# Another order of steps in the first chunk and at a chunk's last transposes, ids loaded in pieces among the reads of packed rows, and the first tile's tail on two queues, in a DLRM tower on one core

## The chip, the core and the metric

The kernel runs on one core of one Trainium2 chip. The metric is the device time of one execution in microseconds (us), and of several runs the median.

## What is computed

A batch of 2048 samples has 27 table lookups each, of rows of 128 floats. All pairs of the 27 rows of a sample are multiplied (351 inner products), 16 dense values are appended, and a small MLP follows.

```python
e = jnp.stack([tbl_0[ids[:, 0]], ..., tbl_26[ids[:, 26]]], axis=1)     # (2048, 27, 128)
xactions = jnp.einsum('bfd,bgd->bfg', e, e)
z = xactions[:, _TRIL_I, _TRIL_J]                                      # 351 pairs
h = jnp.concatenate([z, dense_ctx], axis=1)                            # 367 columns
h = jnp.maximum(h @ W_top1 + b_top1, 0.0)                              # 512
h = jnp.maximum(h @ W_top2 + b_top2, 0.0)                              # 256
y = h @ W_top3
```

Eighteen tables have up to 125000 rows; nine have 1000 or 1250 rows. Everything is float32.

## The kernel before

The batch is cut into 8 chunks of 256 samples, each of two tiles of 128. A chunk goes through these stages.

*Gathers.* GpSimd issues 36 indirect DMAs a chunk, 18 tables by 2 tiles, each of 128 rows. They come in five groups a tile (4, 4, 4, 4, 2). A group waits until ScalarE has copied its ids (`ids_now`), which it does right after it has copied out the group's transposes of the chunk before.

*Selects.* The nine small tables lie in SBUF, each value split in a high and a low part. For a chunk VectorE compares the ids of a table, spread over the partitions (`ids_rep`), with row numbers and so makes one-hots, in 18 sets with a ring of three. TensorE multiplies them with the tables (`select`, tiles `ps_s`), ScalarE copies the result into `feats`. `ids_rep` is loaded by SyncE in three pieces of 384 KB, each of three tables; a piece may come when the one-hots of its tables of the chunk before have been made.

*Turns.* TensorE transposes the gathered rows group by group into `ps_t` (`turn0` and `turn1`, for tile 0 and tile 1), ScalarE copies them into `feats`.

*Products.* Sixteen products a chunk multiply four times four samples' features with themselves into `ps_g`. ScalarE copies the even ones out to `z`, VectorE the odd ones. Among its copies VectorE makes the first three one-hot sets of the next chunk, after the products in `ONE_HOT_AFTER`.

*Packing.* SyncE stores `z` to HBM (`z_dram`, four DMAs), waits for them, and reads back only the pairs that are needed, packed with the pairs along the partitions, with 13 reads of `packed`: 4 for each of three parts of the rows (`load_spans`) and one more (`load_rest`). All of these go on SyncE's one queue.

*MLP.* `layer1`, `layer2` and `layer3` of a chunk run on TensorE in the next chunk, among its products. The lists `STEPS_0` (first chunk), `STEPS` (the chunks of the loop) and `STEPS_LAST` set the order of the steps on TensorE, ScalarE and VectorE. In `STEPS` the first half of layer 1 stands behind the third group of `turn1`.

*The last chunk.* Its MLP is done tile by tile behind the last products (`last1`, `last2`, `last3`). Tile 0's z is stored and read by SyncE alone; the stores and reads of tile 1 are shared out to SyncE, ScalarE (`store_last_part`, `load_last_part`) and GpSimd. ScalarE issues its four reads of tile 1 before it takes the activations of tile 0 in `last_relu1(0)`.

The whole order is written by hand, with semaphores between the engines.

Of the kernel before, what the change touches and what calls it, by code (L numbers as in the profile page):

```python
# [88 lines left out]
def sets_through(i):  # L89
# [5 lines left out]
STEPS_0 = [("select", 0), ("turn0", 0), ("select", 1), ("turn0", 1), ("select", 2), ("turn0", 2), ("select", 3),  # L95
           ("turn0", 3), ("select", 4), ("turn0", 4), ("select", 5), ("turn1", 0), ("select", 6), ("turn1", 1),
           ("select", 7), ("select", 8), ("turn1", 2)] + PRODUCTS[0:4] + [("turn1", 3)] + PRODUCTS[4:8] + [
           ("turn1", 4)] + PRODUCTS[8:]

STEPS = [("select", 0), ("select", 1), ("turn0", 0), ("select", 2), ("turn0", 1), ("select", 3), ("turn0", 2),  # L100
         ("select", 4), ("turn0", 3), ("select", 5), ("turn0", 4), ("select", 6), ("turn1", 0), ("select", 7),
         ("turn1", 1), ("select", 8), ("turn1", 2), ("layer1", 0), ("turn1", 3)] + PRODUCTS[0:2] + [
         ("layer1", 1)] + PRODUCTS[2:5] + [("layer2", 0)] + PRODUCTS[5:8] + [("turn1", 4)] + PRODUCTS[8:12] + [
         ("layer3", 0)] + PRODUCTS[12:]

STEPS_LAST = STEPS + [("last1", 0), ("last2", 0), ("last3", 0), ("last1", 1), ("last2", 1), ("last3", 1)]

assert NT <= 5 and NS % SET_RING == 0 and all(ROWS[f] % RP == 0 for f in SELECTED)
assert N_SELECTED % IDS_PIECE == 0
# [12 lines left out]
ONE_HOT_AFTER = [3, 9, 15]  # L122
# [7 lines left out]
def dlrm_program(nc, ids_gathered, ids_selected, tables, dense_t, w1, b1, w2, b2, w3, y):  # L130
    with ExitStack() as ctx:
# [92 lines left out]
        z_last_by_pool = sem("z_last_by_pool")  # L224
        last_ready = [[sem(f"last_ready{j}_{c}") for c in range(KC)] for j in range(TILES)]
        last_by_pool = sem("last_by_pool")
# [42 lines left out]
        def _(sp):  # L269
            def load_ids_rep(k):  # L270
                for q in range(N_SELECTED // IDS_PIECE):
                    i = q * IDS_PIECE
                    sp.wait_ge(one_hot_made, NS * (k - 1) + sets_through(i + IDS_PIECE - 1))
                    src = ids_selected[i:i + IDS_PIECE, bass.ds(k * CHUNK, CHUNK)]
                    sp.dma_start(ids_rep[:, i:i + IDS_PIECE, :], src.partition_broadcast(P)
                                 ).then_inc(ids_rep_loaded[q], 16)

            def pack(k):
# [8 lines left out]
                sp.wait_ge(z_stored, 16 * QUAD * (k + 1))  # L287
                for c in range(KC):
                    for s in range(QUAD):
                        load_spans(sp, packed, 0, z_dram, c, s, packed_ready)  # L290
                load_rest(sp, packed, slice(0, CHUNK), z_dram, packed_ready)
# [14 lines left out]
            load_ids_rep(1)  # L306
            pack(0)
            with sp.Fori(1, CHUNKS - 1) as k:
                load_ids_rep(k + 1)
                pack(k)  # L310
            last = CHUNKS - 1
            for j in range(TILES):
# [6 lines left out]
                sp.wait_ge(z_by_dve, BANKS // 2 * last + BANKS_TILE // 2 * (j + 1))  # L319
                if j == 0:  # L320
                    for s in range(QUAD):
                        store_z(sp, z_last[j], z_half[j], s, z_last_stored[j])
                    sp.wait_ge(z_last_stored[j], 16 * QUAD)
                    for c in range(KC):
                        for s in range(QUAD):
                            load_spans(sp, packed_last, j * TILE, z_last[j], c, s, last_ready[j][c])
                else:
                    store_z(sp, z_last[j], z_half[j], 0, z_last_stored[j])
                    store_z(sp, z_last[j], z_half[j], 1, z_last_stored[j])
                    sp.wait_ge(z_last_stored[j], 16 * 3)  # L330
                    sp.wait_ge(z_last_by_pool, 16)
                    for s in range(QUAD):
# [442 lines left out]
```

## Time and profile before

| | |
|---|---|
| median of 3 runs | 430.13 us (428.69 to 433.1) |
| profiled execution | 431.18 us, of which the span of the trace is 429.3 us |
| TensorE busy | 375.5 us, 87% of the span |
| GpSimd busy (issue of gathers) | 282.6 us, 66% |
| VectorE busy | 235.2 us, 55% |
| ScalarE busy | 187.4 us, 44% |
| mean granted clock of TensorE | 0.96 |

The profile is of one execution; its own time is 1.05 us over the median. Busy shares are means over the span: the first chunk and a half and the part behind the last products look different from the middle.

### The profile page before, as it was taken

The numbers are of one execution on the slowest core, as the hardware profiler recorded it, in microseconds if no ns is written. First come the engines' busy times: TensorE is split into PE (matmuls) and PEld (weight loads), VectorE is DVE, ScalarE is ACT, GpSimd is POOL, SyncE is SP. The second block draws the span as 40 slices with busy tenths as digits, with TensorE's granted clock in tenths as the row PEclk, the third lists the DMA queues.
The fourth block names the chain that finished last, engine by engine and source line by source line (L and its number), as shares of the span: only waits on it lengthen the run. The fifth ranks groups of instructions, "written<-read, shape, count | busy, mean of one in ns | idle before, by whom it ended". The sixth has DMA issues, their size and how long they took to land.

```text
span 429.3 us, 8292 instructions
## 1 busy us (share of the span) xinstructions
PE 375.5 (87%) x2993; PEld 359.3 (84%) x2993; DVE 235.2 (55%) x247; ACT 187.4 (44%) x347; POOL 282.6 (66%) x308
## 2 busy tenths in 40 slices
PE   3567789941999999999999999999999999999756
PEld 3566789941989998999899999999899989999656
DVE  6477638930148913793359624981489137932201
ACT  7465253630424652366236633565246533662211
POOL 6777777777777777777777777777777777300020
PEclk9888899995999999999999999999999999999969
DMA  8995223334214367332524473449533963200220
GB/s 221 255 225 135 66 77 115 87 76 144 58 49 120 80 82 143 110 91 76 145 70 118 90 110 87 124 90 84 122 122 90 92 117 110 71 7 2 60 43 1
DMA packets 35630, 42.54 MB, mean 99 GB/s; under 512 B 19668, under 2 KB 28557, under 8 KB 35616
## 3 DMA queue, kind: packets, MB, share of 16 engines
q1 hardware_dynamic: 25699, 23.17, 27.3%
q0 software_dynamic: 9376, 19.04, 16.3%
q10 hardware_dynamic: 540, 0.15, 0.2%
q8 instruction: 9, 0.15, 0.1%
q14 instruction: 6, 0.04, 0.0%
HBM read 36.57 MB, written 5.76 MB: 99 GB/s over the span
## 4 chain that ended last, share of the span: by engine, by line
PE 73%; POOL 7%; DMA 6%; issue 5%; DVE 3%; SPq 3%; ACT 2%; ACTq 1%; DVEq 0%; POOLq 0%
PE ps_g L419 22%; PE ps_s L388 14%; PE ps_s L390 13%; PE ps_m L431 9%; POOL gathered L355 7%; PE ps_t L400 6%; PE ps_m L439 6%; DMA gathered<-tbl_dram,ids_now 5%; DVE one_hot L656 2%; SPq L259 2%; ACT feats L546 2%; PE ps_m L447 1%; DMA z_last<-z 1%; PE ps_s L481 1%; ACTq L259 1%
## 5 line engine op out<-in xcount | busy, mean ns | idle before, releaser
L355 POOL DMA_INDIRECT gathered<-tbl_dram,ids_now x288 | 278.0, 965 | 89.4 <-issue 83.2
L656 DVE TENSOR_TENSOR one_hot<-ids_rep,ps_r 125x1280 fp32r<-125x1280 int32 (+1 forms) x144 | 178.8, 1300 | 12.3 <-PE ps_s L390 10.8
L388 PE MATMUL ps_s<-one_hot,table_hi 125*128 125x256 f32 x624 | 163.4, 298 | 9.0 <-DVE table_lo L718 3.2
L390 PE MATMUL ps_s<-one_hot,table_lo 125*128 125x256 f32 x624 | 156.6, 287 | 0.0
L388 PEld LDWEIGHTS ps_s<-one_hot,table_hi 125*128 125x128 f32 x624 | 122.2, 196 | 11.9 <-issue 6.3
L390 PEld LDWEIGHTS ps_s<-one_hot,table_lo 125*128 125x128 f32 x624 | 122.4, 196 | 0.0
L541 DVE COPY z<-ps_g 108x416 f32<-108x416 f32 x64 | 37.8, 590 | 137.9 <-PE ps_g L419 137.5
L419 PE MATMUL ps_g<-feats 128*108 128x104 f32 x1024 | 104.5, 259 | 6.4 <-ACT feats L546 6.4
L419 PEld LDWEIGHTS ps_g<-feats 128*108 128x108 f32 x1024 | 101.4, 175 | 9.5 <-ACT feats L546 8.0
L546 ACT ACTIVATE feats<-ps_t 128x512 f32<-128x512 f32 (+1 forms) x80 | 92.4, 1156 | 24.8 <-PE ps_t L400 24.8
L546 ACT ACTIVATE feats<-ps_s 128x256 f32<-128x256 f32 x72 | 50.1, 695 | 84.2 <-PE ps_s L390 79.6
L546 ACT ACTIVATE z<-ps_g 108x416 f32<-108x416 f32 x64 | 33.3, 520 | 79.2 <-PE ps_g L419 79.1
L400 PE MATMUL ps_t<-ident,gathered 128*128 128x128 f32 x288 | 46.0, 278 | 24.3 <-DMA gathered<-tbl_dram,ids_now 24.3
L400 PEld LDWEIGHTS ps_t<-ident,gathered 128*128 128x128 f32 x288 | 34.3, 143 | 26.7 <-issue 15.0
L431 PE MATMUL ps_m<-packed,w_sb 128*128 128x256 f32 (+1 forms) x168 | 39.9, 387 | 0.0
L431 PEld LDWEIGHTS ps_m<-packed,w_sb 128*128 128x128 f32 (+1 forms) x168 | 31.6, 195 | 4.1
L439 PE MATMUL ps_m<-h,w_sb 128*128 128x256 f32 x112 | 25.5, 380 | 0.0
L246 POOL DMA_DIRECT2D z_last<-z x1 | 0.6, 575 | 36.7 <-DVE z L541 36.7
L583 ACT ACTIVATE h<-ps_m,b_sb 128x256 f32<-128x256 f32 x28 | 11.8, 471 | 26.6 <-PE ps_m L431 26.6
L439 PEld LDWEIGHTS ps_m<-h,w_sb 128*128 128x128 f32 x112 | 20.7, 190 | 2.5
L573 ACT ACTIVATE ids_now<-ids_all 128x4 int32 (+3 forms) x80 | 18.4, 241 | 1.0 <-DMA ids_all<-ids_gathered_dram 1.0
L666 DVE TENSOR_SCALAR h<-ps_m,b_sb 128x256 f32<-128x256 f32 x14 | 6.1, 480 | 17.7 <-PE ps_m L439 17.7
(44 smaller groups left out, 83.2 us busy)
## 6 DMA issues: line engine op xcount, KB each, us to landing
ids_rep<-ids_selected_dram SPq DMA_DIRECT2D x21, 384.0 KB, 11.9
z_dram<-z SPq DMA_DIRECT2D x28, 175.5 KB
gathered<-tbl_dram,ids_now POOLq DMA_INDIRECT x288, 2.5
table_raw<-tbl_dram SPq DMA_DIRECT2D x6, 448.0 KB
table_raw<-tbl_dram SPq DMA_DIRECT2D x3, 560.0 KB
packed<-z_dram SPq DMA_DIRECT2D x56, 29.2 KB
packed<-z_dram SPq DMA_DIRECT2D x28, 26.0 KB
z_last<-z SPq DMA_DIRECT2D x6, 87.8 KB
```

Source lines behind the costliest of these rows:

```text
L259: eng.dma_start(to[0:SPAN * (r1 - r0), c, at + s * nu:at + (s + 1) * nu], spans).then_inc(done, 16)
L355: pool.indirect_dma_start(gathered[:, j, s, :], None, tables[GATHERED[s]], bass.IndirectOffsetOnAxis(ids_now[:, j, s:s + 1], 0),).then_inc ...
L388: pe.matmul(ps_s[:, i % 2, 0:CHUNK], table_hi[:, rows, :], picks, start=(first + b == 0), stop=False)
L390: mm = pe.matmul(ps_s[:, i % 2, 0:CHUNK], table_lo[:, rows, :], picks, start=False, stop=(first + b == BLOCKS[i] - 1))
L400: mm = pe.transpose(ps_t[:, s, :], gathered[:, j, first + s, :], ident[:])
L419: mm = pe.matmul(out, four.rearrange("p s f -> p (s f)"), four[:, :, 1:NF], start=True, stop=True)
L431: mm = pe.matmul(ps_m[:, n, :], w1_sb[0:KROWS[c], c, out * P:(out + 1) * P], packed[0:KROWS[c], c, :], start=(c == 0), stop=(c == KC - 1))
L439: mm = pe.matmul(ps_m[:, n, :], w2_sb[:, c, n * P:(n + 1) * P], h1[:, c, :], start=(c == 0), stop=(c == N1 - 1))
L541: copy(to[0:MS, :, :, u0:u0 + BANK_QUADS].rearrange("p s g u -> p (s g) u"), src).then_inc(done, 1)
L546: return act.activation(dst, src, ACT.Copy)
L573: act.activation(ids_now[:, j, first:first + n], ids_all[:, bass.ds((k * TILES + j) * NG + first, n)], ACT.Copy).then_inc(ids_staged, 1)
L656: dve.tensor_tensor(one_hot[:, at % SET_RING, 0:n * CHUNK].rearrange("p (b s) -> p b s", b=n), ids_rep[0:RP, i, :].unsqueeze(1).broadcast_ ...
```

## The change

In the first chunk the selects run one ahead of the transposes, as they do already in the others. In the loop the last transposes of a chunk (`("turn1", 4)`) stand directly behind layer 2, ahead of products 5 to 7; in the last chunk `layer3` and then the transposes stand between products 7 and 8. The second and third one-hot set of the next chunk are made after products 8 and 13 instead of 9 and 15. SyncE reads the rest first, and then after each part's four reads it issues one piece of the ids for the chunk after the next; before, the three pieces were issued together ahead of a chunk's packing. In the last chunk tile 0's z is stored and read by SyncE and GpSimd together.

```diff
-STEPS_0 = [("select", 0), ("turn0", 0), ("select", 1), ("turn0", 1), ("select", 2), ("turn0", 2), ("select", 3),
...
+STEPS_0 = [("select", 0), ("select", 1), ("turn0", 0), ("select", 2), ("turn0", 1), ("select", 3), ("turn0", 2),
...
+STEPS = SELECTS + [("turn1", 4)] + PRODUCTS[5:12] + [("layer3", 0)] + PRODUCTS[12:]
+
+STEPS_LAST = SELECTS + PRODUCTS[5:8] + [("layer3", 0), ("turn1", 4)] + PRODUCTS[8:] + [
+              ("last1", 0), ("last2", 0), ("last3", 0), ("last1", 1), ("last2", 1), ("last3", 1)]
...
-ONE_HOT_AFTER = [3, 9, 15]
+LAST_BY_POOL = [[0, 4, 2], [0, 0, 4]]
+
+ONE_HOT_AFTER = [3, 8, 13]
...
                 sp.wait_ge(z_stored, 16 * QUAD * (k + 1))
+                load_rest(sp, packed, slice(0, CHUNK), z_dram, packed_ready)
                 for c in range(KC):
                     for s in range(QUAD):
                         load_spans(sp, packed, 0, z_dram, c, s, packed_ready)
-                load_rest(sp, packed, slice(0, CHUNK), z_dram, packed_ready)
+                    if more:
+
+                        load_ids_rep(k + 2, c)
...
-            load_ids_rep(1)
-            pack(0)
-            with sp.Fori(1, CHUNKS - 1) as k:
-                load_ids_rep(k + 1)
-                pack(k)
+            for q in range(N_SELECTED // IDS_PIECE):
+                load_ids_rep(1, q)
+            pack(0, True)
+            with sp.Fori(1, CHUNKS - 2) as k:
+                pack(k, True)
+            pack(CHUNKS - 2, False)
...
+                store_z(sp, z_last[j], z_half[j], 0, z_last_stored[j])
+                store_z(sp, z_last[j], z_half[j], 1, z_last_stored[j])
+                sp.wait_ge(z_last_stored[j], 16 * (2 + j))
+                sp.wait_ge(z_last_by_pool[j], 16 * (2 - j))
+                load_rest(sp, packed_last, cols, z_last[j], last_ready[j][REST])
+                for s in range(QUAD):
+                    load_spans(sp, packed_last, j * TILE, z_last[j], 0, s, last_ready[j][0])
                 if j == 0:
-                    for s in range(QUAD):
-                        store_z(sp, z_last[j], z_half[j], s, z_last_stored[j])
-                    sp.wait_ge(z_last_stored[j], 16 * QUAD)
-                    for c in range(KC):
-                        for s in range(QUAD):
-                            load_spans(sp, packed_last, j * TILE, z_last[j], c, s, last_ready[j][c])
...
+                    load_spans(sp, packed_last, j * TILE, z_last[j], REST, 0, last_ready[j][REST])
+                    load_spans(sp, packed_last, j * TILE, z_last[j], REST, 1, last_ready[j][REST])
...
+            for j in range(TILES):
+                pool.wait_ge(z_by_act, BANKS // 2 * (CHUNKS - 1) + BANKS_TILE // 2 * (j + 1))
+                pool.wait_ge(z_by_dve, BANKS // 2 * (CHUNKS - 1) + BANKS_TILE // 2 * (j + 1))
+                if j == 0:
+                    store_z(pool, z_last[j], z_half[j], 2, z_last_by_pool[j])
+                store_z(pool, z_last[j], z_half[j], 3, z_last_by_pool[j])
+                pool.wait_ge(z_last_stored[j], 16 * (2 + j))
+                pool.wait_ge(z_last_by_pool[j], 16 * (2 - j))
+                if j == 0:
+                    for s in range(QUAD):
+                        load_spans(pool, packed_last, j * TILE, z_last[j], 1, s, last_by_pool[j][1])
+                for s in range(2 if j == 0 else 0, QUAD):
+                    load_spans(pool, packed_last, j * TILE, z_last[j], REST, s, last_by_pool[j][REST])
```

SyncE's queue in one turn of the loop before the change (the stores of z are `z_dram<-z`, their reads `packed<-z_dram`):

```order
38 L275 DMA ids_rep<-ids_selected_dram 128x3x256
...
41 L275 DMA ids_rep<-ids_selected_dram 128x3x256
...
44 L275 DMA ids_rep<-ids_selected_dram 128x3x256
...
51 L246 DMA z_dram<-z 27x1664 x4
52 L287 REGISTER_ALU
53 L259 DMA packed<-z_dram 117x1x64 x8
54 L259 DMA packed<-z_dram 104x1x64 x4
55 L263 DMA packed<-z_dram 13x4x64
```

And after it:

```order
46 L250 DMA z_dram<-z 27x1664 x4
47 L290 REGISTER_ALU
48 L267 DMA packed<-z_dram 13x4x64
49 L263 DMA packed<-z_dram 117x1x64 x4
50 L276 ISA
51 L278 ISA
52 L278 DMA ids_rep<-ids_selected_dram 128x3x256
53 L263 DMA packed<-z_dram 117x1x64 x4
...
56 L278 DMA ids_rep<-ids_selected_dram 128x3x256
57 L263 DMA packed<-z_dram 104x1x64 x4
...
60 L278 DMA ids_rep<-ids_selected_dram 128x3x256
```

The first piece of ids moved from ahead of the chunk's stores to between the first and the second four reads, the second to between the second and the third four, the third behind them.

SyncE's queue in the last chunk before the change (`z_last` is z of one tile in HBM, `packed_last` its packed rows):

```order
60 L246 DMA z_last<-z 27x832 x4
61 L259 DMA packed_last<-z_last 117x1x32 x8
62 L259 DMA packed_last<-z_last 104x1x32 x4
63 L263 DMA packed_last<-z_last 13x4x32
64 L252 DMA packed_last<-dense_t_dram 11x128
65 L252 DMA packed_last<-dense_t_dram 5x128
66 L246 DMA z_last<-z 27x832 x2
67 L259 DMA packed_last<-z_last 117x1x32 x4
```

And after it:

```order
71 L250 DMA z_last<-z 27x832 x2
72 L267 DMA packed_last<-z_last 13x4x32
73 L263 DMA packed_last<-z_last 117x1x32 x4
74 L263 DMA packed_last<-z_last 104x1x32 x2
75 L256 DMA packed_last<-dense_t_dram 11x128
76 L256 DMA packed_last<-dense_t_dram 5x128
77 L250 DMA z_last<-z 27x832 x2
```

Two stores and six reads of tile 0 have left SyncE's queue between its first stores and tile 1's. They are on GpSimd's queue, behind its last gathers:

```order
35 L357 DMA gathered<-tbl_dram,ids_now 128x128 x36
36 L250 DMA z_last<-z 27x832 x2
37 L263 DMA packed_last<-z_last 117x1x32 x4
38 L263 DMA packed_last<-z_last 104x1x32 x2
39 L250 DMA z_last<-z 27x832
40 L263 DMA packed_last<-z_last 104x1x32 x4
```

Its last two rows, of tile 1, were there before.

## Rows read from the trace of the kernel before

**Rows 1.** The page, parts 1 and 5: busy time; groups with busy, mean, idle before.

```profile
PE 375.5 (87%) x2993; PEld 359.3 (84%) x2993; DVE 235.2 (55%) x247; ACT 187.4 (44%) x347; POOL 282.6 (66%) x308
...
L355 POOL DMA_INDIRECT gathered<-tbl_dram,ids_now x288 | 278.0, 965 | 89.4 <-issue 83.2
...
gathered<-tbl_dram,ids_now POOLq DMA_INDIRECT x288, 2.5
```

**Rows 2.** Busy time of 210 to 260: PE, PEld, DVE, ACT, POOL; clock, DMA share, GB/s.

```profile
210.00:260.00 50.00, 49.07 (x404) 47.12 (x402) 28.99 (x32) 22.01 (x42) 37.80 (x41) 1.00 0.49 112
```

**Rows 3.** TensorE's waits: 0 to 60, 60 to 110, 110 to 400 (total, times, longest).

```profile
PE ps_t L400 <- DMA gathered<-tbl_dram,ids_now: 9.7, 5, 3.9
...
PE ps_t L400 <- DMA gathered<-tbl_dram,ids_now: 14.6, 2, 14.0
...
PE ps_g L419 <- ACT feats L546: 5.3, 7, 0.8
PE ps_s L388 <- DVE one_hot L656: 1.0, 6, 0.2
```

**Rows 4.** The chain of waits, 60 to 110 (start, us, what).

```profile
69.49 1.49 DVE one_hot L656
...
91.09 14.41 DMA gathered<-tbl_dram,ids_now
...
105.62 1.11 PE ps_t L400 x4
106.73 3.44 PE ps_m L431 x11
```

**Rows 5.** Timeline of SyncE's queue (start, us, what): chunk 0 to the loop.

```profile
86.85 2.95 SPq L275 DMA_DIRECT2D ids_rep<-ids_selected_dram  x3
115.13 0.79 SPq L252 DMA_DIRECT2D packed<-dense_t_dram  x2
...
177.57 2.54 SPq L246 DMA_DIRECT2D z_dram<-z  x4
183.96 9.18 SPq L259 DMA_DIRECT2D packed<-z_dram  x12
193.18 0.48 SPq L263 DMA_DIRECT2D packed<-z_dram  x1
194.34 3.37 SPq L275 DMA_DIRECT2D ids_rep<-ids_selected_dram  x3
206.47 2.26 SPq L252 DMA_DIRECT2D packed<-dense_t_dram  x2
223.25 2.17 SPq L246 DMA_DIRECT2D z_dram<-z  x4
```

**Rows 6.** DMA issues, us to landing: at 48.56, 194.3 and 197.3.

```profile
ids_rep<-ids_selected_dram SPq DMA_DIRECT2D x1, 384.0 KB, 6.8
...
ids_rep<-ids_selected_dram SPq DMA_DIRECT2D x1, 384.0 KB, 8.0
...
ids_rep<-ids_selected_dram SPq DMA_DIRECT2D x1, 384.0 KB, 15.4
```

**Rows 7.** Timeline of VectorE and of TensorE around a chunk's end and layer 1.

```profile
175.37 0.59 DVE L541 COPY z<-ps_g 108x416 f32<-108x416 f32 x1 [1.32 <-PE ps_g L419]
176.89 0.59 DVE L541 COPY z<-ps_g 108x416 f32<-108x416 f32 x1 [0.93 <-PE ps_g L419]
...
198.53 0.60 PE L400 MATMUL ps_t<-ident,gathered 128*128 128x128 f32 x4
198.97 2.76 PE L431 MATMUL ps_m<-packed,w_sb 128*128 128x256 f32 x12
```

**Rows 8.** Timeline of SyncE's queue behind the first tile's z.

```profile
400.97 9.10 SPq L259 DMA_DIRECT2D packed_last<-z_last  x12
411.42 0.63 SPq L246 DMA_DIRECT2D z_last<-z  x2
413.70 3.15 SPq L259 DMA_DIRECT2D packed_last<-z_last  x4
```

More of the change, by code:

```diff
@@ L223, in dlrm_program @@
         z_last_stored = [sem(f"z_last_stored{j}") for j in range(TILES)]
-        z_last_by_pool = sem("z_last_by_pool")
+        z_last_by_pool = [sem(f"z_last_by_pool{j}") for j in range(TILES)]
         last_ready = [[sem(f"last_ready{j}_{c}") for c in range(KC)] for j in range(TILES)]
-        last_by_pool = sem("last_by_pool")
+        last_by_pool = [[sem(f"last_by_pool{j}_{c}") for c in range(KC)] for j in range(TILES)]
         l1_made = sem("l1_made")
@@ L269, in _, with load_ids_rep, pack @@
         def _(sp):
[L270 to L278, printed above, removed]
+            def load_ids_rep(k, q):
+                i = q * IDS_PIECE
+                sp.wait_ge(one_hot_made, NS * (k - 1) + sets_through(i + IDS_PIECE - 1))
+                src = ids_selected[i:i + IDS_PIECE, bass.ds(k * CHUNK, CHUNK)]
+                sp.dma_start(ids_rep[:, i:i + IDS_PIECE, :], src.partition_broadcast(P)
+                             ).then_inc(ids_rep_loaded[q], 16)
+            def pack(k, more):
                 at_least(sp, l1_made, 2 * k)
@@ L363, in _ @@
             gather(CHUNKS - 1)
-            pool.wait_ge(z_by_act, BANKS // 2 * CHUNKS)
-            pool.wait_ge(z_by_dve, BANKS // 2 * CHUNKS)
-            store_z(pool, z_last[1], z_half[1], 3, z_last_by_pool)
-            pool.wait_ge(z_last_stored[1], 16 * 3)
-            pool.wait_ge(z_last_by_pool, 16)
-            for s in range(QUAD):
-                load_spans(pool, packed_last, TILE, z_last[1], REST, s, last_by_pool)
+            for j in range(TILES):
[11 more added lines that the diff above has]
+                    load_spans(pool, packed_last, j * TILE, z_last[j], REST, s, last_by_pool[j][REST])
         @block.tensor
@@ L463, in last1 @@
                     if n == 0:
-                        by_pool = QUAD if j == 1 and c == REST else 0
+                        by_pool = LAST_BY_POOL[j][c]
                         pe.wait_ge(last_ready[j][c], 16 * (READS[c] - by_pool))
                         if by_pool:
-                            pe.wait_ge(last_by_pool, 16 * by_pool)
+                            pe.wait_ge(last_by_pool[j][c], 16 * by_pool)
                     mm = pe.matmul(ps_last1[j][n], w1_sb[0:KROWS[c], c, n * P:(n + 1) * P],
@@ L594, in load_last_part @@
                 act.wait_ge(z_last_stored[1], 16 * 3)
-                act.wait_ge(z_last_by_pool, 16)
+                act.wait_ge(z_last_by_pool[1], 16)
                 for s in range(QUAD):
```

24 lines of the change are left out of this document (7 added, 17 removed).

## The prediction

> **What bounds the kernel now.** I read the page first, then the busy time by stage, then TensorE's waits, then the chain of waits where TensorE stood still, and last the timeline of SyncE's queue. The page shows TensorE busy for 375.5 us of a span of 429.3, and GpSimd, which issues the gathers, for 282.6 [rows 1]. From the fourth chunk on a chunk lasts 45.7 us (z is stored at 177.57 and again at 223.25, [rows 5]), and in a window of 50 us there TensorE is busy for 49.07 at full clock [rows 2]. So in the middle TensorE's own work is the bound, and whatever makes it wait there is paid in full. GpSimd is close behind: a gather costs it (278.0 + 83.2)/288 = 1.25 us [rows 1], 36 of them 45.1 us.
>
> Three places leave room. In the first 60 us TensorE waits 9.7 us for gathers; between 60 and 110 us it waits 14.0 us in one piece for one more [rows 3]; behind the last products it works through a tail that hangs on stores and reads of z. In the loop the waits are small: 5.3 us in seven of 0.8 for ScalarE's copy of the features [rows 3].
>
> **The long wait in chunk 1.** The chain shows a gather issued at 91.09 that takes 14.41 us to release the transposes [rows 4], where the median is 2.5 [rows 1]. At 86.85 SyncE has issued three pieces of ids in a row [rows 5]. In a later chunk the first of three, issued at 194.3, lands 8.0 us after its issue and the third, issued at 197.3, 15.4 us after its own [rows 6]: at 202.3 and 212.7, so the second and third take 5.2 us each, one behind the other, though all three were issued within 3.4 us. A gather issued beside them comes through only between pieces. In the later chunks this costs nothing, since TensorE gets to a gather long after it was issued.
>
> **The change, part by part.**
>
> *First chunk, selects one ahead of the transposes.* TensorE has a select to do where it waited for a gather. Of the 9.7 us I count 3.5 as won by the end of the chunk: the transposes of tile 1 still wait for the gathers themselves, which GpSimd issues back to back from the start. The 3.5 us are lost again in chunk 1, where the gathers set the pace; they are no term of the sum, and only bring SyncE's work forward.
>
> *Pieces of ids among the reads, chunk 1.* The gather issued at 91.09 could land at 93.6 with the usual 2.5 us, so at most 105.5 - 93.6 = 12 us can be won. The pieces have not gone away: each is still 5.2 us of transfer, and one gather at least will stand behind one. I take 3 us for that: -9 us (from -12 to -4). TensorE also came out of the long wait at half its clock: eleven matmuls of the MLP's first layer took 3.44 us [rows 4], where twelve take 2.76 at full clock, and four transposes 1.11 us where they take 0.60 [rows 4, 7]. Shorter waits will cost part of that again; I take -0.5 us.
>
> *The same in chunks 2 to 6.* Here the edit works against the kernel. Today the reads of the packed rows go first: from 183.96 for 9.18 us, the rest's read at 193.18 [rows 5], and with a gather's 2.5 us to landing [rows 1] the last would be there at 195.7. The first layer starts at 198.97 [rows 7], over 3 us later. After the change eight of the twelve reads stand on SyncE's queue behind the first piece of ids, and four of those behind the second as well. That a transfer waits for the piece ahead on its queue is shown by the pieces themselves [rows 6]; two small loads of dense rows, too, take 0.79 us to issue at 115.13 and 2.26 us at 206.47, where the third piece is still on its way [rows 5].
>
> Counted from the end of the products (E, 176.9, where VectorE starts its last copy of z, [rows 7]): the reads start at 183.96, E + 7.1. Moving the third one-hot ahead of that last copy delays the copy, and so the stores, by 0.56 us: VectorE is free of copy 13 at 175.37 + 0.59 = 175.96, would be free of a one-hot of 1.49 us [rows 4] at 177.45, and starts the copy at 176.89 today. So the reads start at E + 7.7, rest and four reads take 3.6, and the first piece is issued at E + 11.3. It lands 6.8 us later if it runs as the lone piece of chunk 0 did, 8.0 as in the loop [rows 6]: E + 18.1 to 19.3. The second adds 5.2. The eight reads themselves, with gathers between them, add 0.6 to 3 us, an estimate whose lower end is that each hides behind the next and whose upper end takes them at half the pace of their issues (9.18 us for twelve); I take 1.5. All is there at E + 25.4 (23.9 to 27.5). TensorE wants it at 198.97 - 176.9 = E + 22.1, or 21.9 without the 0.2 us that it waits for a one-hot [rows 3]. The wait is **3.5 us a chunk** (2.0 to 5.6), in chunks 2 to 6. In chunk 1 it lies under the wait for gathers, and the reads for chunk 7 are issued without ids. A wait of this length costs clock as well: from nothing, as with the waits of 0.8 us, beside which the clock stays full [rows 2, 3], to the 1.5 us that those matmuls and transposes lost behind the wait of 14 us (0.083 x 12 and 0.51). I take 1.2. Together 5 x (3.5 + 1.2) = **+23.5 us**.
>
> The Trainium skill ("DMA: Bandwidth & Descriptors", section Queues, rings and completion order) says that each DMA engine takes the descriptors of one queue in ring order and switches to another queue only between packets. By that rule too the reads stay behind the ids and a gather slips in between pieces, which agrees with the pieces' landings [rows 6]; it speaks against this part of the change, and by it alone the sum would stand as it does.
>
> *Last transposes of a chunk ahead of products 5 to 7.* ScalarE's copy then lies under three products of 0.76 us each (two between VectorE's copies at 175.37 and 176.89, [rows 7]), and the 0.8 us wait before product 8 goes, in chunks 1 to 6: 5.3/7 x 6 = -4.6 us. Nothing else is late there: between 110 and 400 us TensorE waits for no gather at all [rows 3]. In the last chunk the transposes stay directly ahead of product 8, and layer 3 only changes place with product work: 0.
>
> *One-hots after products 3, 8, 13.* TensorE's waits for the third one, 1.0 us in six [rows 3], go: -1.0; the price is the 0.56 us above, which is in the 23.5.
>
> *Tail on two queues.* Today the stores of tile 0 land and the twelve reads begin at 400.97; SyncE issues them for 9.1 us, and only at 411.42 its two stores of tile 1 [rows 8]. That z is complete much sooner: tile 0's was some 3 us before 400.97, and eight products of 0.76 us, a wait of 0.8 and the small layer 3 later, at about 405.5, tile 1's is. The last reads start at 413.70. ScalarE issues four of them before it takes the first tile's activations. With seven reads on SyncE (9.10/12 = 0.76 each, 5.3 us) and 0.79 for the dense loads [rows 5], tile 1's stores go out at about 407.1, and everything behind them moves from 413.7 to 409.4, since today's wait between the two is 2.3 us: -4.3 us. Bounds: GpSimd's two stores of tile 0 may land later than SyncE's four did, and the last small matmuls may meet half clock; -2.5 to -4.3, I take -4.0.
>
> Of GpSimd's path the Trainium skill (same page, Specifications) gives about 1 us to the first byte against 0.6 for SyncE's; with that the tail would win 0.4 us less. No row here tells the two apart for stores of this size.
>
> **The sum.** -9.0 - 0.5 + 23.5 - 4.6 - 1.0 - 4.0 = +4.4 us. The profiled execution took 431.18 us (span 429.3), so it would take 435.6; against the median of the runs, 430.13, this is **434.5 us**.
>
> **Rivals.** *Reads are not held up* (the reads pass the ids, or the pieces move quickly when they are apart). For it: reads of 29 KB are small, and pieces have only been seen in a row. Against it: the lone piece of chunk 0 took 6.8 us as well. Then the 23.5 is gone: 430.1 - 19.1 = 411 us, or 416 if a wait of 1 us a chunk is left.
>
> *The gathers of chunk 1 still stand behind the pieces*, and the kernel is clearly slower. With the first chunk 3.5 us shorter the pieces start at about 77 instead of 86.85, where tile 1's first gathers are issued, and not its third group. If two pieces catch one gather, the transposes wait for landings near 103, and of the 9 us 2 are left: 430.1 + 11.4 = 441.5 us. It decides at whether the gather issued at 91.09 gets through before the third piece, which needs the chunk's last one-hots (today its issue ends at 86.85 + 2.95 = 89.8, [rows 5]).
>
> *The tail does not come* because GpSimd's stores or its reads of z are late; with the rest as forecast 438.5.
>
> **Chances.** A measurement of this kernel can tell about 1% from no change (the runs before reach from 428.69 to 433.1), so "same" is 425.8 to 434.4. My forecast's case gets 0.60; its time lies at the border, and I give 0.30 of it to slower, 0.24 to the same, 0.06 to faster, for a wait near 2 us. Reads not held up: 0.20, faster. Gathers still held: 0.15, slower. No tail: 0.05, slower in the main. That is 0.26 faster, 0.25 same, 0.49 slower. The range reaches to the first rival's 411 and on the other side past the second's 441.5: 411 to 445.
>
> **What would show it.** In the changed profile the wait of 14 us in chunk 1 should be split into several of 1 to 4 us; the first layer (the matmuls from packed) should have a wait on the reads of z_dram of 2 to 6 us in each of chunks 2 to 6 and none in chunk 7; z stores 49 to 50 us apart instead of 45.7; the 0.8 us waits before product 8 gone but for chunks 0 and 7; SyncE's last two stores issued less than 3 us behind the last products, where they now come 6 us behind. If z is stored every 45 us, the reads were not held up, and my largest term is wrong.

## The result, and the profile after

The changed kernel takes **450.05 us** (median of 4 runs, 447.65 to 452.15), the kernel before beside it 429.54 (4 runs, 428.69 to 433.1). The ratio is 1.0472, 95% interval [1.0422, 1.0521]: 4.7% slower. The forecast was 434.5 us, in a range of 411 to 445. The profiled execution took 447.65 us (span 445.7), 16.5 more than that of before (431.18, span 429.3), and this is the difference whose parts can be read. It was the fastest of its four; the other 4 us between the medians have no trace.

The page of the kernel after, parts 1, 5 and 6 (in part 5: busy, mean ns; idle before, released by; in part 6: us to landing):

```profile
PE 385.2 (86%) x2993; PEld 367.2 (82%) x2993; DVE 235.9 (53%) x247; ACT 187.8 (42%) x347; POOL 286.4 (64%) x316
...
L439 PE MATMUL ps_m<-packed,w_sb 128*128 128x256 f32 (+1 forms) x168 | 51.9, 472 | 17.7 <-DMA packed<-z_dram 17.7
...
gathered<-tbl_dram,ids_now POOLq DMA_INDIRECT x288, 3.8
```

TensorE is busy for 9.7 us more than in [rows 1] though it has the same 2993 instructions, so some ran slower (those of the first layer, L439, took 51.9 us); and the first layer has a wait on the reads of z, which the kernel before did not have at all. Gathers land 3.8 us after their issue instead of 2.5.

TensorE's waits, from 60 to 110 us and from 110 us on (total, times, longest), which answer to [rows 3]:

```profile
PE ps_t L408 <- DMA gathered<-tbl_dram,ids_now: 6.5, 3, 4.8
...
PE ps_m L439 <- DMA packed<-z_dram: 17.7, 4, 4.8
PE ps_t L408 <- DMA gathered<-tbl_dram,ids_now: 5.0, 1, 5.0
...
PE ps_g L427 <- ACT feats L554: 0.8, 1, 0.8
```

The wait of 14.0 us has become three of at most 4.8. In each of chunks 2 to 6 a new one stands ahead of the first layer: in four for the reads, in chunk 2 for a gather (5.0), behind which the reads are no longer late. The waits of 0.8 us for `feats` are down from seven to one there.

SyncE's timeline in one chunk (start, us, what), and the chain of waits there; they answer to [rows 5] and [rows 7]:

```profile
224.29 2.43 SPq L250 DMA_DIRECT2D z_dram<-z  x4
230.40 0.31 SPq L267 DMA_DIRECT2D packed<-z_dram  x1
230.75 3.19 SPq L263 DMA_DIRECT2D packed<-z_dram  x4
234.36 0.42 SPq L278 DMA_DIRECT2D ids_rep<-ids_selected_dram  x1
234.83 3.14 SPq L263 DMA_DIRECT2D packed<-z_dram  x4
238.25 0.63 SPq L278 DMA_DIRECT2D ids_rep<-ids_selected_dram  x1
238.94 4.92 SPq L263 DMA_DIRECT2D packed<-z_dram  x4
244.13 1.23 SPq L278 DMA_DIRECT2D ids_rep<-ids_selected_dram  x1
...
275.86 2.30 SPq L250 DMA_DIRECT2D z_dram<-z  x4
```

```profile
242.61 7.04 DMA packed<-z_dram
249.65 0.04 issue
249.69 5.30 PE ps_m L439 x12
254.99 0.44 PE ps_t L408 x4
```

The last read is issued by 243.9 and lands at 249.65, 2.0 us after the second piece (issued at 238.25, with its landing 9.4 us later). TensorE, ready since 244.9, starts the first layer at 249.69. Then it needs 5.30 us for the twelve matmuls of the layer's first half (the half layer from here on), which took 2.76 [rows 7]. The windows of that stretch (PE, PEld, DVE, ACT, POOL busy; granted clock, DMA share, GB/s) say why:

```profile
210.00:260.00 50.00, 45.23 (x354) 43.12 (x354) 27.26 (x29) 20.67 (x40) 37.81 (x41) 0.93 0.37 98
249.70:255.00 5.30, 5.30 (x14) 4.23 (x15) 0.00 (x0) 0.00 (x0) 4.08 (x5) 0.53 0.40 126
255.00:270.00 15.00, 15.00 (x123) 14.19 (x122) 6.09 (x9) 5.80 (x13) 11.35 (x13) 1.00 0.20 54
```

The granted clock is 0.53 of full speed from the end of the wait to the end of the half layer, so nearly all of it at the lower of the two levels (1.2 GHz), and full afterwards. In the same 50 us of before it was 1.00 throughout [rows 2].

**Where the 16.4 us of span come from**, read from the stores of z (69.66, 131.91, 177.57, ..., 360.26, tile 0's at 397.71 before; 68.11, 120.86, 173.29, ..., 378.35, 414.90 after):

| stretch | before | after | difference | forecast |
|---|---|---|---|---|
| to the second store (chunks 0, 1) | 131.91 | 120.86 | -11.05 | -10.4 |
| five chunks of the loop (2 to 6) | 228.35 | 257.49 | +29.1 | +18.9 |
| last chunk, to tile 0's store | 37.45 | 36.55 | -0.9 | 0 |
| from there to the end | 31.6 | 30.8 | -0.8 | -4.0 |

The forecast's column is the sum's terms: -9.0 - 0.5 and one chunk's share of the steps, -0.93; 5 x (4.7 - 0.93); nothing; the tail. In the loop a chunk lasts 51.5 us on average (51.0 to 52.4).

The tail after, in SyncE's timeline and TensorE's (answers to [rows 8]):

```profile
414.90 0.63 SPq L250 DMA_DIRECT2D z_last<-z  x2
...
418.81 4.59 SPq L263 DMA_DIRECT2D packed_last<-z_last  x6
...
424.36 0.69 SPq L250 DMA_DIRECT2D z_last<-z  x2
...
427.50 3.15 SPq L263 DMA_DIRECT2D packed_last<-z_last  x4
...
431.36 3.10 PE L489 MATMUL ps_s<-ids_rep,w_sb 128*128 128x128 f32 x16 [2.38 <-ACT ids_rep L611]
...
440.20 2.11 PE L489 MATMUL ps_s<-ids_rep,w_sb 128*128 128x128 f32 x16
```

Tile 1's stores are issued 9.5 us behind tile 0's instead of 13.7, as forecast, and yet the end comes only 0.8 us sooner. The same sixteen matmuls take 3.10 us for tile 0 and 2.11 for tile 1.

### The profile page after: what moved, and what is told of

Read it like the earlier page. It is cut to its first block, busy times and chain, and to the rows that moved or that the text cites. A ratio compares the mean times of both kernels' runs of the same rounds, so it can differ in the third digit from the quotient of the medians.

```text
span 445.7 us, 8279 instructions
## 1 busy us (share of the span) xinstructions
PE 385.2 (86%) x2993; PEld 367.2 (82%) x2993; DVE 235.9 (53%) x247; ACT 187.8 (42%) x347; POOL 286.4 (64%) x316
## 4 chain that ended last, share of the span: by engine, by line
PE 46%; POOL 16%; DMA 14%; SPq 9%; issue 9%; DVE 4%; ACTq 1%; ACT 1%; POOLq 0%; DVEq 0%
PE ps_g L427 17%; POOL gathered L357 15%; PE ps_m L439 11%; SPq L263 7%; DMA packed<-z_dram 7%; PE ps_m L447 5%; PE ps_s L396 4%; PE ps_s L398 4%; DVE one_hot L664 3%; DMA gathered<-tbl_dram,ids_now 3%; PE ps_t L408 2%; DMA z_dram<-z 2%; PE ps_s L489 1%; DMA z_last<-z 1%; PE ps_m L455 1%
## 5 line engine op out<-in xcount | busy, mean ns | idle before, releaser
L664 DVE TENSOR_TENSOR one_hot<-ids_rep,ps_r 125x1280 fp32r<-125x1280 int32 (+1 forms) x144 | 179.5, 1302 | 18.9 <-PE ps_s L398 17.4
L396 PE MATMUL ps_s<-one_hot,table_hi 125*128 125x256 f32 x624 | 159.7, 294 | 8.3 <-DVE table_lo L726 4.3
L398 PE MATMUL ps_s<-one_hot,table_lo 125*128 125x256 f32 x624 | 153.7, 284 | 0.0
L396 PEld LDWEIGHTS ps_s<-one_hot,table_hi 125*128 125x128 f32 x624 | 120.9, 194 | 9.5 <-issue 8.1
L398 PEld LDWEIGHTS ps_s<-one_hot,table_lo 125*128 125x128 f32 x624 | 120.9, 194 | 0.0
L427 PE MATMUL ps_g<-feats 128*108 128x104 f32 x1024 | 102.8, 258 | 1.9 <-ACT feats L554 1.9
L439 PE MATMUL ps_m<-packed,w_sb 128*128 128x256 f32 (+1 forms) x168 | 51.9, 472 | 17.7 <-DMA packed<-z_dram 17.7
L408 PE MATMUL ps_t<-ident,gathered 128*128 128x128 f32 x288 | 47.2, 283 | 21.4 <-DMA gathered<-tbl_dram,ids_now 21.4
L439 PEld LDWEIGHTS ps_m<-packed,w_sb 128*128 128x128 f32 (+1 forms) x168 | 39.1, 241 | 25.8 <-DMA packed<-z_dram 18.8
L408 PEld LDWEIGHTS ps_t<-ident,gathered 128*128 128x128 f32 x288 | 35.5, 147 | 25.2 <-issue 12.9
L250 POOL DMA_DIRECT2D z_last<-z x3 | 1.7, 559 | 39.3 <-DVE z L549 39.3
L447 PEld LDWEIGHTS ps_m<-h,w_sb 128*128 128x128 f32 x112 | 20.7, 190 | 2.5
L674 DVE TENSOR_SCALAR h<-ps_m,b_sb 128x256 f32<-128x256 f32 x14 | 6.1, 480 | 17.7 <-PE ps_m L447 17.7
```

Of the source, the lines that this page charges most:

```text
L396: pe.matmul(ps_s[:, i % 2, 0:CHUNK], table_hi[:, rows, :], picks, start=(first + b == 0), stop=False)
L398: mm = pe.matmul(ps_s[:, i % 2, 0:CHUNK], table_lo[:, rows, :], picks, start=False, stop=(first + b == BLOCKS[i] - 1))
L408: mm = pe.transpose(ps_t[:, s, :], gathered[:, j, first + s, :], ident[:])
L427: mm = pe.matmul(out, four.rearrange("p s f -> p (s f)"), four[:, :, 1:NF], start=True, stop=True)
L439: mm = pe.matmul(ps_m[:, n, :], w1_sb[0:KROWS[c], c, out * P:(out + 1) * P], packed[0:KROWS[c], c, :], start=(c == 0), stop=(c == KC - 1))
L447: mm = pe.matmul(ps_m[:, n, :], w2_sb[:, c, n * P:(n + 1) * P], h1[:, c, :], start=(c == 0), stop=(c == N1 - 1))
```

## The experiments

Twelve kernels ran. The kernel before took 431.1 to 432.1 us (medians) beside them; ratios are against it.

**The ids' pieces alone** (and the rest's read first):

```diff
                 sp.wait_ge(z_stored, 16 * QUAD * (k + 1))
+                load_rest(sp, packed, slice(0, CHUNK), z_dram, packed_ready)
                 for c in range(KC):
                     for s in range(QUAD):
                         load_spans(sp, packed, 0, z_dram, c, s, packed_ready)
-                load_rest(sp, packed, slice(0, CHUNK), z_dram, packed_ready)
+                    if more:
+                        load_ids_rep(k + 2, c)
```

> The kernel before with one part of the change: the rest read first and a piece of ids after each four reads. If the reads behind the pieces are the cause, this part alone gains some 9 us in chunk 1 and loses 4.5 us of wait and 2.5 us of half clock in each of chunks 2 to 6: +35 - 9 = +26, about 455 us. Rival, that the other parts of the change cost the time (the shifted copy of z, the tail): this kernel would be faster than before, near 420 us.

Measured 453.74 us (449.11 to 454.32), ratio 1.0474 [1.0383, 1.0564]. TensorE's waits from 110 us on:

```profile
PE ps_m L434 <- DMA packed<-z_dram: 14.4, 5, 4.3
PE ps_g L422 <- ACT feats L549: 4.6, 6, 0.8
PE ps_t L403 <- DMA gathered<-tbl_dram,ids_now: 3.1, 1, 3.1
```

The half layer behind one of these waits, from TensorE's timeline:

```profile
251.94 4.48 PE L434 MATMUL ps_m<-packed,w_sb 128*128 128x256 f32 x12 [3.64 <-DMA packed<-z_dram]
```

This edit alone makes the kernel as slow as the whole change does.

**Everything but that.** The three pieces together at the start of a turn, as before; the rest of the change stays:

```diff
-                    if more:
-
-                        load_ids_rep(k + 2, c)
...
-            pack(0, True)
-            with sp.Fori(1, CHUNKS - 2) as k:
-                pack(k, True)
-            pack(CHUNKS - 2, False)
+            load_ids_rep(1)
+            pack(0)
+            with sp.Fori(1, CHUNKS - 1) as k:
+                load_ids_rep(k + 1)
+                pack(k)
```

> The changed kernel with the three pieces of ids issued together at a turn's start again, all else as changed. Reads behind pieces as the cause: no wait at the first layer, the long wait of chunk 1 is back, the order of the steps gains 0.8 us in six chunks and the one-hots some: 422 to 425 us. Rival, other parts: 445 us or more.

Measured 420.74 us (419.75 to 421.41), ratio 0.975 [0.9682, 0.9818]. The long wait of chunk 1 is there again (11.0 us), and a chunk of the loop lasts 44.1 us in four of the five. All other edits together win 2.5%, and the pieces among the reads turn that into a loss of 4.7%.

**The tail alone:**

> The kernel before with the first tile's tail on two queues alone. By the changed kernel's profile the last reads start nearly 4 us earlier and half of TensorE's clock takes 3 of them back: 1 us faster than before. By my prediction: 4 us faster. Rival, GpSimd's stores or reads are late: the same or slower.

The edit is the last part of the diff ahead of the prediction: stores and reads of tile 0 on SyncE and GpSimd. Measured 430.45 us (10 runs, 426.53 to 433.62), ratio 0.997 [0.9922, 1.0018]: no difference that can be told, and my -4 us is outside the interval (0.991 would be needed). In its profile the stretch from tile 0's store to the end is 29.5 us, 2.1 less than before.

**The steps alone** (`STEPS_0`, `STEPS`, `STEPS_LAST`, `ONE_HOT_AFTER`):

> The kernel before with the new order of steps and the one-hots after 3, 8, 13; ids, packing and tail as before. My terms: the waits of 0.8 us ahead of product 8 go in chunks 1 to 6 (-4.6) and those for one-hots (-1.0), nothing else: 431.4 - 5.6 = 426 us. The kernel with everything changed but the ids took 420.7 and has chunks of 44.1 us instead of 45.7, so the steps may be worth 1.56 a chunk: 5 x 1.56 = 7.8, and with 1.6 lost again in chunk 1, about 425 (ratio 0.984). The rest first (one read moved) and the tail are left then for the difference to 420.7: 3 to 4 us. Rival: the 1.56 a chunk comes from the rest being read first or from noise of one profile; then the chunks here last 45 us and more and the time is 427 to 429.

Measured 421.02 us (420.05 to 426.0), ratio 0.9783 [0.9735, 0.9831]: the steps are worth 10 us, not 5.6, and as far as the intervals tell they are all that the second kernel won. Two stores of z in SyncE's timeline:

```profile
175.40 2.53 SPq L248 DMA_DIRECT2D z_dram<-z  x4
219.33 2.42 SPq L248 DMA_DIRECT2D z_dram<-z  x4
```

And the busy times between 210 and 260 us, TensorE first:

```profile
210.00:260.00 50.00, 50.00 (x432) 48.83 (x430) 30.89 (x35) 23.09 (x44) 37.77 (x40) 1.00 0.53 107
```

A chunk lasts 44.0 us instead of 45.7, and TensorE has no gap left. More went than the waits: the products of a chunk take 12.23 us from end to end instead of 13.24, where the wait among them was 0.76, and the selects 18.4 instead of 19.0, where the wait was 0.2. Why TensorE loses the rest around a short wait is not shown.

**The clock.** Ten discarded matmuls ahead of the wait for the reads, so that TensorE comes out of it at work:

```diff
-                    pe.wait_ge(packed_ready, PACKS * (m + 1))
                     pe.wait_ge(y_made, 1 + m)
+                    for _ in range(0 if isinstance(m, int) else WARM):
+                        pe.matmul(ps_m[:, 0, :], w1_sb[0:KROWS[0], 0, 0:P], w2_sb[0:KROWS[0], 0, :], start=True, stop=True)
+                    pe.wait_ge(packed_ready, PACKS * (m + 1))
```

> The changed kernel with ten matmuls whose result is thrown away ahead of the wait for the packed reads in each turn of the loop (not in the last chunk). They fill most of a wait of 4.7 us. If 2.5 us a chunk are lost to half clock behind the wait, chunks 2 to 6 gain 12 us, chunk 1, which has no such wait, loses 4: about 441 us. Rival, that the slow first layer comes from something else (packed rows still landing): no gain, 454 us.

Measured 442.44 us (438.04 to 444.16), ratio 1.0232 [1.0135, 1.0329], where the changed kernel has 1.0472. The half layer then, in the chain of waits:

```profile
243.84 6.81 DMA packed<-z_dram
...
250.69 2.87 PE ps_m L442 x12
```

And the window of that stretch, with the granted clock third from the end:

```profile
250.70:253.60 2.90, 2.90 (x14) 2.53 (x15) 0.00 (x0) 0.01 (x1) 2.29 (x3) 1.00 0.46 146
```

The reads land as late as in the changed kernel, the half layer runs at full clock in 2.87 us, and a chunk lasts 49.0 us on average instead of 51.5. The slower matmuls are the clock, and 2.5 us a chunk is its price.

**Queue or shared engines.** The pieces go on ScalarE's queue, the first two some 2 us earlier in a chunk than in the changed kernel; reads and gathers stay where they are:

```diff
-                    if more:
-                        load_ids_rep(k + 2, c)
...
                     if kind == "select":
                         copy_selected(k, i)
+                        if more and not is_first(k) and i in IDS_AFTER:
+                            load_ids_rep(k + 1, IDS_AFTER.index(i))
```

`IDS_AFTER` is [3, 5, 8]: a piece is issued after ScalarE's copies of these selects.

> The changed kernel with the pieces of ids in chunks 1 to 6 issued by ScalarE on its own queue, behind its copies of selects 3, 5 and 8, so at nearly the moments at which SyncE issues them. If the reads are late because they stand behind the pieces in SyncE's queue, they pass now: no wait at the first layer, about 415 us. Rival: a piece holds the DMA engines whichever queue it is on, and lets one DMA of each other queue through when it ends, as with the gathers: the reads are as late or later, 445 us or more.

Measured 429.35 us (10 runs, 425.69 to 438.04), ratio 0.9924 [0.9886, 0.9963]: between the two. Its waits from 110 us on:

```profile
PE ps_m L437 <- DMA packed<-z_dram: 9.9, 5, 2.8
PE ps_t L406 <- DMA gathered<-tbl_dram,ids_now: 2.5, 1, 2.5
```

One chunk's reads on SyncE's queue and the pieces on ScalarE's, in the timeline:

```profile
225.54 10.79 SPq L264 DMA_DIRECT2D packed<-z_dram  x12
226.64 0.39 ACTq L609 DMA_DIRECT2D ids_rep<-ids_selected_dram  x1
231.29 0.38 ACTq L609 DMA_DIRECT2D ids_rep<-ids_selected_dram  x1
```

And the half layers of two chunks in TensorE's timeline:

```profile
242.14 2.87 PE L437 MATMUL ps_m<-packed,w_sb 128*128 128x256 f32 x12 [2.40 <-DMA packed<-z_dram]
...
288.67 4.55 PE L437 MATMUL ps_m<-packed,w_sb 128*128 128x256 f32 x12 [2.14 <-DMA packed<-z_dram]
```

In chunks 3 to 6, where a wait for the reads stands alone, it is 2.2 us on average instead of 4.4. But this is not because the reads pass a piece on another queue. They land 2.0 us after the second piece on average (1.6 to 2.4), and in the changed kernel it was 1.9 (1.4 to 2.6). The piece itself is earlier: counted from a chunk's first store of z it is issued at 12.2 us instead of 13.5 to 14.3 and lands at 20.6 to 21.1 instead of 22.7 to 23.4, and the reads come 2.1 us sooner with it. The traffic between 228 and 231 us (queue: packets, MB, share of the 16 engines; then what was issued), while the first piece moves on ScalarE's queue, q10, and the reads are on SyncE's, q1:

```profile
q10 hardware_dynamic: 253, 0.26, 90.9%
q1 hardware_dynamic: 3, 0.00, 0.1%
...
packed<-z_dram SPq DMA_DIRECT2D x4, 29.2 KB
```

SyncE issues four reads in these 3 us, and 3 of 256 packets are theirs. So the reads are held up beside a piece on another queue as well, and this run does not show that the order of SyncE's queue costs anything by itself; a run with the pieces on another queue at the old moments is missing. (The profiled execution took 434.0 us, 4.7 over the median.) The Trainium skill ("Trainium Kernel Development and Optimization", section Key Constraints) says that issuing from several queues only saves the sequencer's issue time, since all run on the same DMA engines; the unchanged 2.0 us behind the second piece agree with that. In "DMA: Bandwidth & Descriptors", section Queues, rings and completion order, the Trainium skill has each DMA engine take the queues in turn, packet by packet. By that the reads would have moved between the piece's packets; here 3 packets in 3 us were theirs, and the measurement decides. What holds them is open.

**Thin pieces.** One table of three per piece, 128 KB instead of 384, at the same places from chunk 2 on. The ids of the two other tables are left out there, so their selects work on old ids:

```diff
+            def load_thin(k, q):
...
+                src = ids_selected[i:i + 1, bass.ds(k * CHUNK, CHUNK)]
+                sp.dma_start(ids_rep[:, i:i + 1, :], src.partition_broadcast(P)
+                             ).then_inc(ids_rep_loaded[q], 16)
...
-                        load_ids_rep(k + 2, c)
+                        load_thin(k + 2, c)
```

> The changed kernel with pieces of ids of a third of their size from chunk 2 on (one table of three; the ids of the others stay those of chunk 1, so these selects are of wrong rows). If the transfer time of a piece, 5.2 us, is what the reads wait for, two pieces cost 3.5 us instead of 10.4 and the reads land before the first layer: no wait, about 412 us. Rival, a fixed cost of a DMA between reads: most of the wait stays, over 435 us.

Measured 415.07 us (414.58 to 415.59), ratio 0.9636 [0.9575, 0.9696]. Pieces land in 3.0 us, and no wait for the reads is left. It is the size of the piece ahead, not the number of DMAs, that holds them.

**Only where it pays.** The kernel before with the pieces among the reads in the first packing alone, where chunk 1's long wait is made; in the others the three stand together behind the reads:

```diff
+                    if more and is_first(k):
+                        load_ids_rep(k + 2, c)
+                if more and not is_first(k):
+                    for c in range(KC):
+                        load_ids_rep(k + 2, c)
```

> The kernel before with pieces among the reads in chunk 1 only, and together behind the reads in the others. If chunk 1's gain of some 9 us holds: 421 us. Rival: with TensorE 9 us earlier in chunk 2, the three pieces together catch a gather that it now needs, and some of the gain is given back there: 424 to 430 us.

Measured 430.61 us (10 runs, 425.4 to 436.94), ratio 0.9944 [0.9894, 0.9995]. The second store of z comes at 122.26 instead of 131.91, and the next 54.45 us later instead of 45.7. SyncE's timeline in chunk 2:

```profile
129.43 9.52 SPq L259 DMA_DIRECT2D packed<-z_dram  x12
139.62 2.79 SPq L274 DMA_DIRECT2D ids_rep<-ids_selected_dram  x3
```

The chain of waits beside it:

```profile
139.84 13.04 DMA gathered<-tbl_dram,ids_now
```

And TensorE's waits from 110 us on, first row:

```profile
PE ps_t L405 <- DMA gathered<-tbl_dram,ids_now: 6.6, 1, 6.6
```

A gather issued at the same moment as three pieces lands 13.0 us later, now in chunk 2. In chunk 1 the gathers set the pace (GpSimd issues back to back), and where TensorE has caught up with them the pieces that stand together hurt one chunk further on.

**Behind the reads and apart.** All thirteen reads first; then a piece behind them, one behind the first and one behind the second half of layer 1. SyncE's loop is written out for this; the rest is the changed kernel:

```diff
+                if more:
+                    load_ids_rep(k + 2, 0)
+                    sp.wait_ge(l1_made, 2 * k + 1)
+                    load_ids_rep(k + 2, 1)
+                    sp.wait_ge(l1_made, 2 * k + 2)
+                    load_ids_rep(k + 2, 2)
```

> The changed kernel with all reads first and the pieces behind them and apart: the first behind the reads, the second when the first half of the first layer is done, the third after its second half (SyncE's loop is written out). No read stands behind a piece and no gather behind more than one: chunk 1 keeps its gain, chunks 2 to 6 lose nothing, 412 to 415 us. If spacing alone is no help to gathers, chunk 1 or 2 shows a wait of over 8 us and it takes 420.

Measured 417.17 us (413.46 to 419.13), ratio 0.9704 [0.9634, 0.9773]. No wait for the reads; from 110 us on this is left:

```profile
PE ps_t L411 <- DMA gathered<-tbl_dram,ids_now: 5.2, 5, 1.3
```

Chunk 1 lasts 51.1 us instead of 62.3. A chunk of the loop lasts 45.3 us, 1.2 more than with the steps alone. GpSimd's gathers between 165 and 345 us (busy, mean ns; idle before):

```profile
L360 POOL DMA_INDIRECT gathered<-tbl_dram,ids_now x145 | 136.8, 944 | 44.2 <-issue 42.7 <-ACT ids_now L584 1.5
```

GpSimd issues one gather after another, (136.8 + 44.2)/145 = 1.25 us each, which makes 44.9 us for the 36 of a chunk. So a chunk of 45.3 us is at the pace of the gathers' issue, and nothing that TensorE saves in the loop can shorten it by much. That chunks of 44.0 us were possible with the steps alone is most likely because the gathers had got ahead while TensorE waited 14.3 us for one in chunk 1; no run tests that.

**The tail's clock.** The last kernel with discarded matmuls in the tail's waits, first too many, then half as many, and without:

```diff
+            def keep_busy(count):
+                for _ in range(count):
+                    pe.matmul(ps_m[:, 0, :], w1_sb[0:KROWS[0], 0, 0:P], w2_sb[0:KROWS[0], 0, :], start=True, stop=True)
...
+                    keep_busy(WARM[0])
...
+                    keep_busy(WARM[1])
```

The first call stands ahead of `last1(0)`'s waits, with 6 and then 3, the second ahead of `last2(0)`'s, with 14 and then 7.

> The previous kernel (all reads ahead of the ids, pieces apart; 417.2 us, tail included), with 6 matmuls into an unused bank ahead of the first tile's last1 and 14 ahead of its last2; their results are thrown away. My theory: behind the last products TensorE waits some 1.6 and 3.6 us, comes out at half clock and spends 3.6 us on last2 of tile 0 where the same sixteen matmuls take 2.1 at full clock, and this has swallowed part of the tail's 4 us. With the waits filled, last2 of tile 0 takes 2.1 to 2.4 us, and the end comes 1.5 to 2.5 us sooner: about 415 us, a ratio of 0.965. Rival: the end hangs on the stores and reads of tile 1, not on TensorE's clock; then last2 is faster, TensorE waits longer for tile 1's reads, and the time stays at 417, a ratio of 0.970 or more.

> The kernel of e9 with 3 and 7 discarded matmuls instead of 6 and 14. In the trace of e9 each of them was two passes of 0.22 us, so the 14 took 6.2 us and ran 2.5 us past the moment at which ScalarE's first activation was there; last2 of tile 0 itself took 1.95 us as expected. My theory (half clock behind the waits of the tail costs 1.6 us there): the time from tile 0's first store of z to the end, 29.6 us in e8 and 30.4 in e9, is about 28 here, and the ratio about 0.004 under that of the same kernel without them, 0.966. Rival: the matmuls delay the tile's own work by as much as they win; then that stretch stays at 29.6 and the two kernels are alike.

> The kernel of e8 once more, on the same chip as e11, as its yardstick: 417 us, a ratio of 0.970; from tile 0's first store of z to the end 29.6 us.

Measured: with 6 and 14, 416.21 us (414.57 to 417.31), ratio 0.9646 [0.9615, 0.9678]; with 3 and 7, **413.82 us** (412.06 to 416.33), ratio 0.9597 [0.9547, 0.9646]; without, on the same chip as the latter, 417.84 us (416.7 to 419.87), ratio 0.9687 [0.9642, 0.9732]. Windows of tile 0's `last2` and of what follows, in the kernel without:

```profile
399.66:403.40 3.74, 3.74 (x16) 3.46 (x16) 0.00 (x0) 0.63 (x3) 0.00 (x0) 0.50 0.06 9
403.40:409.70 6.30, 5.60 (x30) 5.59 (x29) 0.77 (x3) 0.48 (x2) 0.00 (x0) 0.55 0.00 0
```

And in the one with 3 and 7:

```profile
400.30:402.46 2.16, 2.16 (x16) 1.97 (x16) 0.00 (x0) 0.72 (x3) 0.00 (x0) 1.00 0.09 14
402.46:408.60 6.14, 5.34 (x44) 5.15 (x44) 0.83 (x4) 1.14 (x4) 0.00 (x0) 1.00 0.00 0
```

TensorE comes out of a wait of 3.7 us at 0.50 of full speed and stays near it for 10 us. At full clock `last2` takes 2.16 us instead of 3.74, and from tile 0's store to the end it is 28.0 us instead of 32.0. In the first trace of the same kernel without them `last2` took 3.56 us too, but what follows was at full clock again, and the stretch was 29.6 us:

```profile
402.05:408.40 6.35, 5.33 (x44) 5.14 (x44) 1.05 (x5) 1.14 (x4) 0.00 (x0) 1.00 0.00 0
```

So by the traces the discarded matmuls win 1.6 to 4.0 us there, and by the medians 4.0. The count matters: 14 matmuls ran about 2.5 us past the activations that `last2` waits for, and that stretch was 30.3. The kernel with 3 and 7 beats the one before by 4.0%, and the changed one by more.

## Why the prediction was wrong

The direction and the place were right, the size was not: +20.5 us by the medians where +4.4 was forecast.

*Reads behind the pieces* (3.5 us a chunk): that a piece ahead holds up the reads is shown (the pieces alone, everything but the pieces, thin pieces, pieces behind the reads), and the wait was 4.4 us (17.7/4), inside my 2.0 to 5.6. That the order on SyncE's queue is what does it is not shown: on another queue the reads landed as long after the piece. The terms are best seen from a chunk's first store of z. The second piece was to land 22.1 to 23.3 us after it and landed at 22.7 to 23.4. The reads were to be there at 24.2 (E + 25.4, with the store 1.2 behind E); in chunks 3 to 6 they came at 24.4 to 25.4, 25.0 on average. TensorE wanted them at 20.6, as forecast (20.7). I also wrote that by the rule of the Trainium skill ("DMA: Bandwidth & Descriptors", section Queues, rings and completion order) a gather slips in between pieces. The rule switches between packets, so by it a gather would not wait for a piece; between 235 and 238 us of the changed kernel four gathers are issued and 2 of 224 packets are theirs, and the measurement decides.

*The clock* (1.2 us a chunk): **this is the step that failed.** I took it from what half layer and transposes lost behind chunk 1's 14 us, 1.5 us, and made that the upper bound. It was 2.5: the whole half layer ran at the lower level. Eleven matmuls in 3.44 us [rows 4] are far from 5.30 for twelve, so there the clock had come back early in the group; that this row bounds the loss from above was an assumption. With the pieces alone a wait of 3.6 us was followed by a half layer of 4.5 us, with the whole change 4.8 by 5.30. The length of the wait does not settle it: with the pieces on ScalarE's queue, 2.4 us was followed by 2.87 in one chunk and 2.1 by 4.55 in another.

*The five chunks together* were off by 29.1 - 18.9 = 10.3 us. The waits ahead of the half layers took 17.7 + 5.0 = 22.7 us where the sum has 17.5, which is 5 us. The five half layers took 26.9 us where five at full clock take 13.8, so the clock cost 13 us where the sum has 6, which is 7 us and the largest part.

*The steps* (-4.6 and -1.0; the first is 5.3/7 x 6, which makes 4.5): worth 10 us alone. In the changed kernel they won some 2 us more in the five chunks than the 4.65 of the sum, which is what the two excesses above leave over. But the sum took them as independent of wait and clock, and they are not. With the pieces alone a chunk lasts 51.3 us and the wait for the reads is 3.5 on average in chunks 3 to 6; with the steps and the rest added it is 51.5 and 4.4. What TensorE saves ahead of the first layer it waits there in part, and the longer wait costs more clock.

*Chunk 1*: nearly right. The wait was split, though one part is 4.8 us and not at most 4; the group of transposes ahead of the first layer starts at 96.3 instead of 105.6; and chunks 0 and 1 together won 11.05 us where 10.4 was forecast. The first chunk won 1.55 us and not 3.5; whether chunk 1 lost that again, as I wrote, can't be told.

*The tail* (-4.0): wrong. SyncE and GpSimd do what was described (stores of tile 1 4.2 us earlier against tile 0's), but TensorE's clock took some 3 us of it. I named half clock there, let it reach down to -2.5 and took -4.0. In the kernel with 3 and 7 discarded matmuls the stretch is 3.6 us shorter than before (31.6 to 28.0), close to the forecast's term.

*The last chunk* (0): -0.9, the same wait ahead of product 8 as in the others.

*The rivals.* "Reads are not held up" and "the gathers of chunk 1 still stand behind the pieces" did not come; the 441.5 of the latter lay nearer to the result by chance. "The tail does not come" did, on top of my forecast and for another reason. The range counted it only alone. Its upper end should have held the bounds of wait and clock together with a lost tail: 5 x (5.6 + 1.5 - 4.7) + 4 over 434.5 is 450.5.

## What to carry to other kernels

A small transfer that something waits for must not be issued close behind a large one, even if it is issued in time, and another queue did not help it here. Put the large ones behind the last small one, apart from each other, and look at what else stands in their way (here the gathers). A new wait of TensorE is to be priced also with the whole group of matmuls behind it at half clock, here 2.5 us behind one of 4.8 and 1.6 to 4 us in the tail; if it can't be removed, matmuls that are thrown away and end with the wait buy the clock back, and too many cost what they run over. Savings ahead of a wait that ends on a transfer are lost in it, in part or wholly: work out which of the two is last before adding terms. And once TensorE's waits are gone, look for the engine that is next: here GpSimd issues 36 gathers in 44.9 us, whatever TensorE does.

## What the hardware showed that I had not expected

A piece of 384 KB spread over the partitions, the second of a chunk, takes 9.0 to 9.4 us with reads beside it in chunks 3 to 6, and little else moves meanwhile, though the DMA engines have room: between 235 and 238 us of the changed kernel their share is 0.45, and the four gathers issued there move 2 of 224 packets. The same happens to reads on another queue than the piece's (3 of 256 packets between 228 and 231 us, with four reads issued). Over the run gathers land in 3.8 us (median) rather than 2.5 where single pieces stand among the reads, and one beside three pieces took 13.0. And TensorE, once at the lower level, stayed near it for 10 us of one tail, though it was busy for 9.3 of those 10 us; in another trace of the same kernel it was back at full clock after 3.6 us. In both the same matmuls at the very end ran at full clock.
